# A longer lag of the value products, and an earlier place for the last pair's scaling, in a Flamingo layer with routed experts

## The edit

LAG goes from 3 to 4 and the buffers of `p_hi` and `p_lo` (NP) from 4 to 5. The copy of the last head's output and sums (T_O7) moves from step 3 to step 4. The scaling of the last pair (T_NORM for pair 0) moves from step 11 to step 10; at step 10 GpSimd's list has it ahead of `rstd_of`, the addition and the power of the layer norm (T_RSTD is 10). The value projections, placed by LAG, now stand in steps 12 to 15 of pair 3 and 0 to 3 of the next pair 0 (before: 11 to 15 and 0 to 2), and two of them change PSUM banks.

```diff
-LAG = 3
-NP = 4
+LAG = 4
+NP = 5
...
-T_O, T_O7, T_O0, T_SUM, T_DEN, T_NORM, T_OUT, T_RES = 4, 3, 16, 5, (7, 8), (11, 11), (12, 13, 14, 15), 14
+T_O, T_O7, T_O0, T_SUM, T_DEN, T_NORM, T_OUT, T_RES = 4, 4, 16, 5, (7, 8), (10, 11), (12, 13, 14, 15), 14
...
     if kind == "v":
-        return (0, 1, 0, 0, 1, 0, 0, 0)[which]
+        return (0, 1, 0, 1, 0, 0, 0, 0)[which]
```

## What the kernel has to compute

```python
sim = jnp.einsum('bihd,bjhd->bhij', q, k) * SCALE      # q from layernorm(x), k and v from ctx_768
attn = jax.nn.softmax(sim, axis=-1)
out = jnp.einsum('bhij,bjhd->bihd', attn, v)
x = x + jnp.tanh(g_xattn[0]) * (out.reshape(B, Nq, HEADS * DIM_HEAD) @ Wo + bo)
x = x + jnp.tanh(g_ffn[0]) * _L0_ffn_ref(_layernorm(x, axis=-1), ...)   # 8 experts, top 2, and a shared one
```

## Baseline

| | before |
|---|---|
| device time, median of 3 | 1582.14 us |
| profiled execution: its own time, its span | 1578.85 us, 1577.1 us |
| TensorE busy in the span | 93% |
| VectorE, ScalarE, GpSimd busy | 55%, 56%, 62% |
| window 610 to 755 us: TensorE, GpSimd busy | 140.60, 108.72 us of 145 |
| window 755 to 895 us: TensorE, GpSimd busy | 135.77, 107.80 us of 140 |
| windows 470 to 610 and 895 to 1040 us: TensorE busy | 136.34 us of 140, 142.64 us of 145 |
| `denp<-rden_dram`, 64 DMAs: from issue to landing, median | 2.9 us |

### Its profile

The page is one execution under the profiler, slowest core; times in us unless marked ns, Lnnn a source line. Parts: engine busy times, 40 slices in busy tenths (PEclk is TensorE's granted clock), DMA queues, the critical chain, the costliest instruction groups (busy, mean ns, idle before and its releaser), DMA issues. The chain is left out here.

```text
span 1577.1 us, 21081 instructions
## 1 busy us (share of the span) xinstructions
PE 1468.6 (93%) x6137; PEld 1093.0 (69%) x6137; DVE 871.2 (55%) x1412; ACT 875.8 (56%) x1630; POOL 984.7 (62%) x861
## 2 busy tenths in 40 slices
PE   3999999999999999999999999999487999999978
PEld 1677777777777777777777777776354676776745
DVE  5667657756766776676677577655131222222244
ACT  2588768658757876866886686686021222222211
POOL 3478658668858858876886885788123666544300
PEclk8899999999999999999999999999799999999999
DMA  4112113113211311311231131125841222222173
GB/s 133 28 35 68 48 36 86 47 28 81 75 27 41 101 41 28 95 47 28 57 86 47 41 88 28 41 62 181 234 144 51 64 64 64 68 64 64 51 244 112
DMA packets 78588, 115.50 MB, mean 73 GB/s; under 512 B 19844, under 2 KB 54148, under 8 KB 78224
## 3 DMA queue, kind: packets, MB, share of 16 engines
q1 hardware_dynamic: 67632, 90.74, 20.2%
q0 software_dynamic: 8992, 18.96, 3.9%
q10 hardware_dynamic: 1856, 4.47, 1.2%
HBM read 62.18 MB, written 26.65 MB: 56 GB/s over the span
## 5 line engine op out<-in xcount | busy, mean ns | idle before, releaser
L485 POOL TENSOR_TENSOR p_lo<-probs,p_hi 128x512 fp32r<-128x512 f32 x512 | 664.5, 1315 | 278.8 <-ACT p_hi L643 277.4
L935 DVE TENSOR_REDUCE mcol<-psMS 128x1 fp32r<-128x1024 f32 x256 | 313.3, 1224 | 163.7 <-PE psMS L1270 160.6
L641 ACT ACTIVATE probs<-bank 128x512 f32<-128x512 f32 x512 | 307.4, 600 | 165.7 <-PE bank L1298 154.8
L643 ACT ACTIVATE p_hi<-bank 128x512 fp32r<-128x512 f32 x512 | 305.1, 596 | 0.0
L1297 PE MATMUL bank<-q,k 128*128 128x512 f32 x512 | 224.8, 439 | 0.6
L1311 PE MATMUL bank<-p_hi,v_hi 128*128 128x512 f32 x512 | 205.3, 401 | 5.0 <-POOL p_lo L485 5.0
L1298 PE MATMUL bank<-q,k 128*128 128x512 f32 x512 | 202.4, 395 | 0.0
L1313 PE MATMUL bank<-p_lo,v_hi 128*128 128x512 f32 x512 | 201.7, 394 | 0.0
L1312 PE MATMUL bank<-p_hi,v_lo 128*128 128x512 f32 x512 | 200.7, 392 | 0.0
L1270 PE MATMUL psMS<-k,q 128*128 128x512 f32 x512 | 163.2, 400 | 7.9 <-DVE mcol L935 5.6
L560 POOL DMA_INDIRECT y_dram<-ys,id_i x72 | 70.5, 979 | 115.6 <-DVE ys L1169 113.1
(11 more groups left out here) (182 smaller groups left out, 2152.8 us busy)
## 6 DMA issues: line engine op xcount, KB each, us to landing
k<-k SPq DMA_DIRECT2D x64, 256.0 KB, 3.5
q<-q SPq DMA_DIRECT2D x64, 128.0 KB, 2.3
denp<-rden_dram SPq DMA_DIRECT2D x64, 128.0 KB, 2.9
w<-y_dram SPq DMA_DIRECT2D x16, 512.0 KB, 8.8
xb<-in_x SPq DMA_DIRECT2D x8, 512.0 KB, 4.6
x_dram<-xb SPq DMA_DIRECT2D x8, 512.0 KB, 3.8
xn_dram<-xn SPq DMA_DIRECT2D x8, 512.0 KB, 5.1
xn2T_dram<-xn2T SPq DMA_DIRECT2D x8, 512.0 KB, 3.2
```

Of the source, the lines that this page charges most:

```text
L485: nc.gpsimd.tensor_tensor(p_lo[:, n % NP, :], probs[:, n % NB, :], p_hi[:, n % NP, :].bitcast(F32), ALU.subtract).then_inc(p_lo_ok, 1)
L641: nc.scalar.activation(probs[:, n % NB, :], psS[n % 2], ACT.Exp, scale=SCALE).then_inc(exp_done, 1)
L643: nc.scalar.activation(p_hi[:, n % NP, :], psS[n % 2], ACT.Exp, scale=SCALE).then_inc(p_hi_ok, 1)
L935: nc.vector.reduce_max(mcol[:, h % 2, t:t + 1], psMS[:], AX.X).then_inc(mx_done, 1)
```

## Measured

New time over old: 0.9829, so faster.

The changed kernel takes 1553.54 us (median of 4 runs, 1551.87 to 1555.69) against 1581.72 us before on the same chip (4 runs): 28.2 us less, a ratio of 0.9829 with a 95% interval of 0.9805 to 0.9852.

What follows compares the result with a forecast made beforehand. TensorE is busy 136 to 143 us of each 140 to 145 us attention window, so only its waits can be won: 13, 3 and 1 us, 17 off 1582.1, give 1565 us, 8 times in 10 between 1559 and 1576.

Steps and rivals of the forecast that it cites:

- The wait on `oT`: Output product, seven elements: scaling first on GpSimd leaves 0.7 to 1.0 us of each 2.87 us wait, gaining about 13 us.
- The wait on `p_lo`: Attention's low parts: the fourth step of lag covers their lateness and takes 3 us off 5.0 us of waits.
- The value projections: They start a step later and two neighbours no longer share a bank: 1 us off 4.7 us on `v_lo`.
- The way to the other side: Later sums copy delays broadcast 3 us or more past step 10: about 1590 us; slower by over 0.2% given 0.05.

## Review

### Why the prediction was right about the wait and wrong about the sum

The main cause of the gain is the earlier place of the last pair's scaling on GpSimd: moved alone, it took 21.1 us off (ratio 0.9853, 0.9806 to 0.9901), of the 28.2 us (0.9829) of the whole change. The longer lag with its buffers, banks and the later copy of the sums, without the earlier scaling, took 5.3 us off (0.9965, 0.9942 to 0.9987). The two ratios multiplied give 0.982, so the parts about add up. The forecast was 1565 us with a range from 1559 to 1576; measured were 1553.5. Two terms of its sum failed: the half clock that followed the wait stood in it with nothing (5.9 us in the trace), and the gain on the low parts with 3 us, where the steps that waited for them became 8.4 us shorter.

**The wait on `oT`: the right mechanism, with one wait too many.** The prediction said that the scaling would stand first on GpSimd at step 10, would then be held up by the landing of the broadcast sums, and would leave 0.7 to 1.0 us of each 2.87 us wait, a gain of 7 x 1.9 = 13 us. The total fell from 18.7 to 6.9 us, 1.0 per element, a gain of 11.8. GpSimd did wait for the broadcast (0.4 to 0.9 us per element). But only six waits were 2.85 to 2.88 us long; seven of them would be 20 us and not 18.7. The seventh, in the last element (GpSimd's rows of the scaling and what stands before it, then the output product), before:

```profile
996.82 2.53 POOL L485 TENSOR_TENSOR p_lo<-probs,p_hi 128x512 fp32r<-128x512 f32 x2 [0.23 <-ACT p_hi L643]
999.31 1.26 POOL L478 TENSOR_TENSOR oT<-oT,denp 128x512 f32<-128x512 f32 x1
...
1000.62 1.99 PE L1284 MATMUL bank<-wo,oT 128*128 128x256 f32 x8 [1.55 <-POOL oT L478]
```

There is no next element whose layer norm needs the power, and without addition and power ahead of the scaling the wait is 1.55 us. With them merely put behind the scaling in every element, both at step 11, all seven waits were 1.55 us, 10.8 in all: two thirds of the gain on this wait is the order, one third the step.

**What the sum left out: the half clock that followed the wait.** The prediction priced the wait at its idle time and no more. The granted clock fell to half (1.2 GHz) after it in three of the seven elements of the profiled execution before, and steps 12 and 13 there were 5.9 us longer together than in the elements that kept 2.4 GHz. All three were among the six with the long wait. That the idle time is the reason was shown by giving TensorE twelve unneeded products to do in it, in each of the seven elements: 7.1 us faster (0.9952, 0.9931 to 0.9973), no half clock in the attention past its start, 4.9 us less in attention. With the scaling left at step 11 and the longer lag alone, it was there too, in four elements; with the scaling moved alone, or only the order changed, it was in none. It could have been read beforehand: the granted clock is 0.81 in the 9 us around step 12 of element 2 (of 0 to 7), and the same output products took 3.78 us in element 1 and 1.99 in element 4. The element picked for the forecast happened to be one that kept its clock. The Trainium skill, "TensorE: Matmul & The Clock Gate", section "HAM oscillation — how this bites in real kernels", describes this pattern, a wait in a loop that lets the gate fall so that the next burst of products starts at the half rate; this case's trace agrees in kind (a granted clock of 0.50 in the first 3.4 us of products after the wait), but not after every such wait: three of six here, and four of six with the longer lag alone.

**The wait on `p_lo`: the right mechanism, mis-sized.** The prediction said that the longer lag would cover low parts that come late, and took 3 us off the 5.0 us that the table of waits gave. The steps that held these waits took 64.7 us before and 56.3 after, 8.4 us less; 56.2 with the longer lag alone and 63.9 with the scaling moved alone, so this came with the lag and not with the scaling. A table of waits counts idle time from the modelled end of the matmul before, and the products overlap: they start 0.23 us apart and are drawn 0.39 us long. One of them, before:

```profile
631.41 0.40 PE L1298 MATMUL bank<-q,k 128*128 128x512 f32 x1
632.09 0.50 PE L1311 MATMUL bank<-p_hi,v_hi 128*128 128x512 f32 x1 [0.28 <-POOL p_lo L485]
632.42 0.39 PE L1312 MATMUL bank<-p_hi,v_lo 128*128 128x512 f32 x1
632.65 0.39 PE L1313 MATMUL bank<-p_lo,v_hi 128*128 128x512 f32 x1
```

The start of L1311 came 0.68 us after the one before it instead of 0.23, and L1312 0.33 after that: 0.55 us lost, where the wait is put at 0.28. Waits under 0.16 us show up not at all as PE's idle time; the rows of the weight loads show them (before, PEld waited 16.3 us in 30 places for `p_lo`, after, 2.6 us in 4). The Trainium skill says in "Perfetto Trace Analysis", section "Tensor Engine Instruction (MATMUL, LD_WEIGHTS)", that the profiler estimates a matmul's end and does not observe it; the rows agree, as the distance of 0.23 us between starts is what the steps add up to. Whether the lag or the fifth buffer took these waits away was not tried apart. Not all of it is net: the rest of attention became 3.1 us longer, and 1.7 us of that are told in the next paragraph.

**The value projections: 1 us forecast.** The prediction counted 1 us off 4.7 us of waits on `v_lo`. Of these, 1.49 us lay ahead of attention. In attention 1.7 us were lost: the wait moved from one product to another and grew. The rows are the waits from 52.7 to 1095 us before and from 48.9 to 1068 us after:

```profile
PE bank L1254 <- DVE v_lo L919: 3.2, 7, 0.7
```

```profile
PE bank L1277 <- DVE v_lo L919: 4.9, 7, 1.1
```

The first step of attention started 3.8 us earlier, with the longer lag alone too: one projection fewer and a shorter bank wait lie ahead of it, the first row before, the second after.

```profile
50.34 0.47 PE L1254 MATMUL bank<-wv_hi,ctx_hi 128*128 128x512 f32 x1 [1.49 <-DVE v_lo L919]
```

```profile
47.65 0.47 PE L1254 MATMUL bank<-wv_hi,ctx_hi 128*128 128x512 f32 x1 [0.36 <-DVE v_lo L919]
```

A part of that is the clock of the start, which varies: two kernels whose start is the same as before's (the one with the wait filled and the one with only the order changed) began attention at 50.6 us instead of 52.7, and against them less than 2 us are left.

**The way to the other side did not come about.** A scaling held up for 3 us or more by the later copy of the sums was feared. In the seven elements it was held up for 0.4 to 0.9 us each, 4.4 us together, in the changed kernel, and for 4.5 us together with the old lag and the old copy. The one step of delay cost nothing that these traces show.

The sum as measured in the two traces: -3.8 at the start, -17.8 in the steps of the output product (11.8 of it wait, the rest half clock), -8.4 in the steps that waited for `p_lo`, +3.1 in the rest of attention, +1.5 behind it: the 25.4 us by which the span became shorter. The medians differ by 28.2 us; the other 2.8 lie between executions.

### What to carry to other kernels

Where an engine works through its list in order, ask for a result that a busy TensorE waits for ahead of everything that nobody waits for yet: putting an addition and a power (1.3 us) behind the scaling took 1.3 us off each of six waits, and 11.8 us off the kernel, as the half clock after them went too. Price a wait of TensorE by the distance between starts, not by idle time alone, and look at the granted clock behind each occurrence, not behind one. If such a wait can't be shortened, filling it with products that nobody needs can pay by itself (7.1 us here). The filling should be no longer than the wait: where the wait was 1.55 us, 2.97 us of it cost 1.0 us.

### What the runs showed of the hardware

- Waits of TensorE of 2.85 to 2.88 us went with a granted clock of 0.5 in three of six cases in one execution and in four of six in another. Those of 1.6 us or less on the same operand did in none of 23 cases in five executions. Where the half clock came, step 12 cost 0.8 to 1.6 us more.
- The spread of the times fits this: 19 runs of the kernel before span 16.2 us (1572.97 us at a mean granted clock of 0.983 to 1589.21 us at 0.970), 10 runs of the one with the wait filled 5.1 us, 4 runs of the one with only the order changed 1.2 us, 4 of the changed kernel 3.8 us. But 4 runs with the scaling moved alone, whose trace has no half clock in attention either, span 5.4 us, so the half clock need not be all of it.
- Adding 84 products of 0.23 us to an engine that is busy for 93% of the span made the kernel faster; 72 of them went into waits of about their own length (2.97 us of products, 2.85 to 2.9 us of wait).
- The two broadcasts of the sums are issued 0.5 us apart, and the scaling needs both. In the seven elements of the changed kernel it could start 3.3 to 3.8 us after the first issue; the page's median for one broadcast is 2.9 us.
